# A decoder layer on eight cores: another written order of every engine, and five experts instead of four computed for one sequence at a time

## The edit

`ALONE` goes from 4 to 5: expert 4 is now two units of its own kind (m4 for A, m11 for B) where it had been two joint units. There are still 16 units: before, m0 to m3 alone for A, m4 to m11 joint, m12 to m15 alone for B; after, m0 to m4, m5 to m10, m11 to m15. The loader, which follows the visits, makes 11 loads of an expert where it made 10. The four lists are written anew; the set of other stages in them is the same, but for the 13 filler transposes, which go. The diff, with the parts of the lists ahead of these cut:

```diff
--- before.py
+++ after.py
@@ -47,7 +47,7 @@
 
 
 Unit = namedtuple("Unit", "expert seqs chunks")
-ALONE = 4
+ALONE = 5
 UNITS = [*[Unit(e, (0,), range(EC)) for e in range(ALONE)],
          *[Unit(e, (0, 1), range(h * EC // 2, (h + 1) * EC // 2)) for e in range(ALONE, E) for h in range(2)],
          *[Unit(e, (1,), range(EC)) for e in reversed(range(ALONE))]]
@@ -134,73 +134,73 @@
 
 
 TENSOR_ORDER = """
...
-A.scores1.10 A.scores1.11 B.first0.10 B.first0.11 A.values1.2 B.first0.12 B.first0.13 A.values1.3 B.first0.14 B.first0.15 A.wp0
-A.out1 B.turn0 idle1.0 A.adT1 B.first1.0 B.first1.1 A.wp1 B.first1.2 B.scores0.0 B.scores0.1 B.first1.3 B.first1.4 B.scores0.2
-B.scores0.3 B.scores0.4 B.first1.5 B.scores0.5 B.values0.0 B.scores0.6 B.first1.6 A.h1T B.scores0.7 B.first1.7 A.cqkv0 B.first1.8
-A.cqkv1 B.first1.9 B.first1.10 B.scores0.8 B.values0.1 B.first1.11 B.scores0.9 B.first1.12 B.scores0.10 B.first1.13 A.kpT
-B.scores0.11 B.values0.2 A.qpT B.first1.14 B.first1.15 B.values0.3 A.cs0 B.turn1 A.cs1 A.cs2 A.cs3 B.scores1.0 B.out0 A.cpT0
-A.cpT1 A.cpT2 A.cpT3 B.scores1.1 B.scores1.2 B.scores1.3 A.cpv0 A.cpv1 B.scores1.4 B.scores1.5 B.values1.0 B.scores1.6 A.cpvT
-B.scores1.7 B.scores1.8 B.values1.1 A.caT B.scores1.9 B.scores1.10 B.scores1.11 A.cwo B.adT0 B.values1.2 B.values1.3 B.wp0 A.h2T
-B.out1 m0.up0 m0.up1 m0.up2 B.adT1 A.lg B.wp1 m0.up3 m1.up0 m1.up1 m1.up2 B.h1T m1.up3 B.cqkv0 B.cqkv1 m0.down0 m0.down1 m2.up0
-B.kpT B.qpT m2.up1 B.cs0 B.cs1 m2.up2 B.cs2 B.cs3 B.cpT0 m2.up3 B.cpT1 m1.down0 B.cpT2 B.cpT3 m1.down1 B.cpv0 B.cpv1 m3.up0 B.cpvT
-m3.up1 B.caT m3.up2 B.cwo m3.up3 m2.down0 B.h2T m2.down1 B.lg m4.up0 m4.up1 m3.down0 m3.down1 m5.up2 m5.up3 m4.down0 m4.down1
-m6.up0 m6.up1 m5.down0 m5.down1 m7.up2 m7.up3 m6.down0 m6.down1 m8.up0 m8.up1 m7.down0 m7.down1 m9.up2 m9.up3 m8.down0 m8.down1
-m10.up0 m10.up1 m9.down0 m9.down1 m11.up2 m11.up3 m10.down0 m10.down1 m12.up0 m12.up1 m12.up2 m12.up3 m11.down0 m11.down1 m13.up0
-m13.up1 m13.up2 m13.up3 m12.down0 m12.down1 m14.up0 m14.up1 m14.up2 m14.up3 m13.down0 m13.down1 m15.up0 m15.up1 m15.up2 m15.up3
-m14.down0 m14.down1 m15.down0 m15.down1
...
+B.first0.9 B.first0.10 B.first0.11 A.scores1.11 B.first0.12 A.values1.2 B.first0.13 A.values1.3 B.first0.14 B.first0.15 A.wp0
+A.out1 B.turn0 B.first1.0 B.scores0.0 B.first1.1 B.first1.2 B.scores0.1 A.adT1 B.scores0.2 A.wp1 B.first1.3 B.scores0.3
+B.scores0.4 B.first1.4 B.scores0.5 B.first1.5 B.values0.0 A.h1T B.first1.6 A.cqkv0 A.cqkv1 B.first1.7 B.scores0.6 B.first1.8
+B.first1.9 B.scores0.7 B.scores0.8 B.values0.1 B.scores0.9 A.kpT A.qpT B.first1.10 B.scores0.10 B.scores0.11 B.first1.11 A.cs0
+B.first1.12 B.first1.13 A.cs1 A.cs2 A.cs3 A.cpT0 A.cpT1 B.values0.2 B.first1.14 B.first1.15 A.cpT2 A.cpT3 B.turn1 A.cpv0 A.cpv1
+B.values0.3 B.scores1.0 B.scores1.1 A.cpvT B.scores1.2 B.out0 B.scores1.3 B.scores1.4 A.caT B.scores1.5 A.cwo B.values1.0
+B.scores1.6 B.scores1.7 B.scores1.8 B.values1.1 B.scores1.9 B.scores1.10 B.scores1.11 A.h2T B.adT0 B.values1.2 B.values1.3 A.lg
+B.wp0 B.out1 m0.up0 m0.up1 m0.up2 m0.up3 m1.up0 B.adT1 m1.up1 B.wp1 m1.up2 m1.up3 m0.down0 m0.down1 B.h1T m2.up0 B.cqkv0 B.cqkv1
+m2.up1 m2.up2 m2.up3 B.kpT B.qpT m1.down0 B.cs0 B.cs1 B.cs2 m1.down1 B.cs3 B.cpT0 m3.up0 B.cpT1 m3.up1 m3.up2 B.cpT2 B.cpT3 m3.up3
+B.cpv0 B.cpv1 m2.down0 m2.down1 B.cpvT m4.up0 B.caT m4.up1 B.cwo m4.up2 m4.up3 m3.down0 B.h2T m3.down1 B.lg m5.up0 m5.up1 m4.down0
+m4.down1 m6.up2 m6.up3 m5.down0 m5.down1 m7.up0 m7.up1 m6.down0 m6.down1 m8.up2 m8.up3 m7.down0 m7.down1 m9.up0 m9.up1 m8.down0
+m8.down1 m10.up2 m10.up3 m9.down0 m9.down1 m11.up0 m11.up1 m11.up2 m11.up3 m10.down0 m10.down1 m12.up0 m12.up1 m12.up2 m12.up3
+m11.down0 m11.down1 m13.up0 m13.up1 m13.up2 m13.up3 m12.down0 m12.down1 m14.up0 m14.up1 m14.up2 m14.up3 m13.down0 m13.down1
+m15.up0 m15.up1 m15.up2 m15.up3 m14.down0 m14.down1 m15.down0 m15.down1
 """.split()
...
 VECTOR_ORDER = """
...
-m4.gu B.gt B.eq m3.acc0 m5.hg m5.gu m6.hg m6.gu B.tie B.ahead B.place B.top B.kept B.total B.rtotal m5.acc0 B.weights m5.acc1
-m7.hg m7.gu m8.hg m8.gu m7.acc0 m7.acc1 m9.hg m9.gu m10.hg m10.gu m9.acc0 m9.acc1 m11.hg m11.gu m12.hg m12.gu m11.acc0 m11.acc1
-A.out_mv m13.hg m13.gu m12.acc1 m14.hg m14.gu m13.acc1 m15.hg m15.gu m14.acc1 m15.acc1 B.out_mv A.out B.out
...
+m4.hg m4.gu m3.acc0 m5.hg B.tie B.ahead B.place m5.gu m4.acc0 m6.hg m6.gu B.top m7.hg B.kept B.total m7.gu B.rtotal B.weights
+m6.acc0 m6.acc1 m8.hg m8.gu m9.hg m9.gu m8.acc0 m8.acc1 m10.hg m10.gu m11.hg m11.gu m10.acc0 m10.acc1 m12.hg m12.gu m11.acc1
+m13.hg m13.gu m12.acc1 m14.hg m14.gu A.out_mv A.out m13.acc1 m15.hg m15.gu m14.acc1 m15.acc1 B.out_mv B.out
 """.split()
...
 SCALAR_ORDER = """
...
-B.h1T_sb m1.th B.cqkv_sb B.qpT_sb B.cp0 B.cp1 B.cpT0_sb B.cp2 B.cpT1_sb B.cp3 B.cpT2_sb B.cpT3_sb B.cpv_sb m2.th B.caT_sb B.ss2
-B.h2T_sb B.el m3.th m4.th m5.th m6.th m7.th m8.th m9.th m10.th m11.th m12.th m13.th m14.th m15.th
...
+B.adT_sb1 B.h1T_sb m1.th B.cqkv_sb B.qpT_sb m2.th B.cp0 B.cp1 B.cpT0_sb B.cp2 B.cpT1_sb B.cp3 B.cpT2_sb B.cpT3_sb m3.th B.cpv_sb
+B.caT_sb B.ss2 B.h2T_sb m4.th m5.th B.el m6.th m7.th m8.th m9.th m10.th m11.th m12.th m13.th m14.th m15.th
 """.split()
 GPSIMD_ORDER = """
-A.x_bias A.x_beta B.x_bias B.x_beta A.root1 A.x1_bias A.root2 A.root3 B.root1 B.x1_bias B.root2 B.root3 A.x2_bias B.x2_bias
+A.x_bias A.x_beta B.x_bias A.root1 A.x1_bias A.root2 A.root3 A.x2_bias B.x_beta B.root1 B.x1_bias B.root2 B.root3 B.x2_bias
 A.rs_ms0 A.rs_ms1 A.rstd4 A.sine A.cv B.rs_ms0 A.rms2 A.acc0 B.rs_ms1 B.rstd4 B.sine B.cv B.rms2 B.acc0 A.out_root B.out_root
 """.split()
 
 ORDER = [*TENSOR_ORDER, *VECTOR_ORDER, *SCALAR_ORDER, *GPSIMD_ORDER]
 
-IDLE = {"idle1.0": 13}
+IDLE = {}
 
```

More of the change, by code:

```diff
@@ L136 @@
 TENSOR_ORDER = """
[L137 to L145, removed]
@@ L146 @@
-B.first0.5 A.scores1.6 A.scores1.7 A.adT0 B.first0.6 A.scores1.8 B.first0.7 A.values1.1 B.first0.8 B.first0.9 A.scores1.9
-A.scores1.10 A.scores1.11 B.first0.10 B.first0.11 A.values1.2 B.first0.12 B.first0.13 A.values1.3 B.first0.14 B.first0.15 A.wp0
-A.out1 B.turn0 idle1.0 A.adT1 B.first1.0 B.first1.1 A.wp1 B.first1.2 B.scores0.0 B.scores0.1 B.first1.3 B.first1.4 B.scores0.2
-B.scores0.3 B.scores0.4 B.first1.5 B.scores0.5 B.values0.0 B.scores0.6 B.first1.6 A.h1T B.scores0.7 B.first1.7 A.cqkv0 B.first1.8
@@ L158 @@
-m10.up0 m10.up1 m9.down0 m9.down1 m11.up2 m11.up3 m10.down0 m10.down1 m12.up0 m12.up1 m12.up2 m12.up3 m11.down0 m11.down1 m13.up0
-m13.up1 m13.up2 m13.up3 m12.down0 m12.down1 m14.up0 m14.up1 m14.up2 m14.up3 m13.down0 m13.down1 m15.up0 m15.up1 m15.up2 m15.up3
-m14.down0 m14.down1 m15.down0 m15.down1
+A.xT A.k rows0 A.q A.v A.kf0 rows1 A.ctxT0 A.qf0 B.xT A.ctxT1 B.k A.kv0 A.kv1 B.q A.at0 A.at1 A.xk0 A.xk1 A.atT B.v A.wo B.kf0
+B.qf0 A.xv0 A.xv1 A.x1T A.xv2 A.h0 A.h1 A.h2 A.h3 A.w2_0 A.w2_1 A.w2_2 A.w2_3 B.ctxT0 B.ctxT1 B.kv0 B.kv1 B.xk0 B.xk1 A.x2T B.at0
@@ new lines @@
+B.at1 A.xq0 A.xq1 B.xv0 B.atT A.stack0 B.wo B.xv1 B.xv2 A.stack1 A.first0.0 A.first0.1 A.first0.2 B.x1T A.first0.3 A.first0.4
+A.first0.5 B.h0 A.first0.6 A.first0.7 B.h1 A.first0.8 A.first0.9 B.h2 A.first0.10 A.first0.11 B.h3 A.first0.12 A.first0.13 B.w2_0
+A.first0.14 A.first0.15 B.w2_1 B.w2_2 A.turn0 A.first1.0 B.w2_3 A.first1.1 A.scores0.0 A.scores0.1 A.first1.2 A.first1.3
+A.scores0.2 A.first1.4 A.scores0.3 A.first1.5 A.scores0.4 A.first1.6 A.scores0.5 A.first1.7 A.values0.0 A.first1.8 A.scores0.6
@@ new lines @@
+A.scores0.7 A.first1.9 A.first1.10 A.scores0.8 A.first1.11 A.values0.1 A.first1.12 A.first1.13 A.scores0.9 B.x2T A.scores0.10
+A.first1.14 A.first1.15 B.xq0 B.xq1 A.scores0.11 A.turn1 B.stack0 A.values0.2 A.values0.3 A.scores1.0 A.scores1.1 A.scores1.2
+A.out0 A.scores1.3 A.scores1.4 A.scores1.5 A.values1.0 B.stack1 B.first0.0 B.first0.1 A.scores1.6 A.scores1.7 A.scores1.8
+B.first0.2 A.values1.1 B.first0.3 B.first0.4 A.adT0 B.first0.5 B.first0.6 A.scores1.9 B.first0.7 B.first0.8 A.scores1.10
+B.first0.9 B.first0.10 B.first0.11 A.scores1.11 B.first0.12 A.values1.2 B.first0.13 A.values1.3 B.first0.14 B.first0.15 A.wp0
@@ L176 @@
-A.top A.kept A.total A.rtotal A.weights m0.acc0 B.rca B.ca m2.hg m2.gu m1.acc0 B.x4 B.h2n B.lg_sb B.lmax m3.hg m3.gu m2.acc0 m4.hg
-m4.gu B.gt B.eq m3.acc0 m5.hg m5.gu m6.hg m6.gu B.tie B.ahead B.place B.top B.kept B.total B.rtotal m5.acc0 B.weights m5.acc1
-m7.hg m7.gu m8.hg m8.gu m7.acc0 m7.acc1 m9.hg m9.gu m10.hg m10.gu m9.acc0 m9.acc1 m11.hg m11.gu m12.hg m12.gu m11.acc0 m11.acc1
-A.out_mv m13.hg m13.gu m12.acc1 m14.hg m14.gu m13.acc1 m15.hg m15.gu m14.acc1 m15.acc1 B.out_mv A.out B.out
+A.xT_sb init pd_sb A.v_sb rows1_sb B.xT_sb A.kf_sb A.qf_sb A.kv_sb sel lam0 A.den A.rden A.at_sb B.v_sb lam2 A.sum1 A.xk_lo
@@ new lines @@
+A.stats1 A.mean1 A.dev1 A.x1 B.kf_sb B.qf_sb A.xv_sb A.sum2 A.stats2 A.mean2 A.dev2 A.y A.stats3 A.mean3 B.kv_sb A.x2 B.xk_lo
+B.den B.rden B.at_sb A.xq_lo B.sum1 B.stats1 B.mean1 B.dev1 B.x1 A.mx0.0 A.mx0.1 A.mx0.2 A.mx0.3 A.mx0.4 A.mx0.5 A.mx0.6 A.mx0.7
```

(27 more changed lines are left out.)

## What the kernel has to compute

```python
# x: (16, 112, 256), ctx: (16, 375, 256); float32
x = _layernorm(x + _L0_attn_ref(x, ...))        # linear attention (elu features) and a gelu FFN of 1024
x = _layernorm(x + _L0_xattn_ref(x, ctx, ctx, ...))  # differential attention, 16 heads, over 375 keys
x = _layernorm(x + _L0_ffn_ref(x, ...))         # causal attention (16 heads, 4 kv heads), then experts

def _L0_ffn_ref(...):
    ...
    h = _rmsnorm(x, ln2_w).reshape(-1, HID)
    logits = jnp.einsum('th,eh->te', h, gate_w)
    rprobs = jax.nn.softmax(logits, axis=-1)
    topw, topi = jax.lax.top_k(rprobs, TOPK)     # 2 of 8
    topw = topw / jnp.sum(topw, axis=-1, keepdims=True)
    ...
    for e in range(E):                           # 8 experts, FFN = 512
        g = jax.nn.silu(h @ w1.T) * (h @ w3.T)
        out = out + jnp.einsum('tf,hf->th', g, w2[e]) * wfull[:, e:e + 1]
    return x + out
```

## Where the time went without the edit

| | before |
|---|---|
| time, median of 3 runs | 243.9 us (241.82 to 245.03) |
| the profiled execution | 243.48 us, span 241.2 us on its slowest core, 3 |
| spans of the 8 cores | 236.8 to 241.2 us |
| mean granted TensorE clock, cores 0 to 7 | 0.961 0.954 0.954 0.940 0.955 0.962 0.948 0.961 |
| busy share: TensorE, weight loads, VectorE, ScalarE, GpSimd | 92%, 75%, 54%, 39%, 16% |
| chain that ended last: TensorE, ScalarE, VectorE, issue, GpSimd | 66%, 11%, 10%, 9%, 3% |

### Its profile

How to read it: one execution, slowest core, us unless ns; L and a number is a source line. 1 busy time by engine, 2 the same in 40 slices (tenths; PEclk the granted TensorE clock), 3 DMA queues, 4 the chain that set the end, 5 groups by cost and what they waited for, 6 DMA issues and landing times.

```text
span 241.2 us, 4026 instructions; the slowest of 8 cores (236.8 to 241.2 us)
## 1 busy us (share of the span) xinstructions
PE 221.3 (92%) x1584; PEld 179.9 (75%) x1584; DVE 130.4 (54%) x318; ACT 95.1 (39%) x208; POOL 39.0 (16%) x71
## 2 busy tenths in 40 slices
PE   6999999999989799699969879998899999999992
PEld 6779888978856576465544579776799999999981
DVE  2866362647897547578941345792462543325333
ACT  2261292173487856655697502274220100011000
POOL 8962020120040010212000421200200000000001
PEclk9995699999999979979976997999999999999998
DMA  6999205201579601500000420252400247150001
GB/s 119 213 304 262 91 15 130 52 0 42 138 226 309 266 3 27 234 4 0 3 0 0 149 114 1 58 205 64 200 0 0 82 183 247 36 242 0 0 0 38
DMA packets 10946, 24.46 MB, mean 101 GB/s; under 512 B 1790, under 2 KB 8112, under 8 KB 9648
## 3 DMA queue, kind: packets, MB, share of 16 engines
q1 hardware_dynamic: 10540, 23.83, 31.8%
q10 hardware_dynamic: 388, 0.39, 0.6%
HBM read 21.68 MB, written 0.23 MB: 91 GB/s over the span
## 4 chain that ended last, share of the span: by engine, by line
PE 66%; ACT 11%; DVE 10%; issue 9%; POOL 3%; POOLq 0%; DVEq 0%
PE psum L1155 33%; PE psum L1526 7%; PE psum L1370 5%; PE psum L1394 4%; ACT big L749 4%; PE psum L1407 4%; PE psum L1325 3%; POOL SMX L544 2%; ACT QS L698 2%; ACT QS L705 2%; DVE MX L945 2%; PE psum L1164 2%; PE psum L1180 1%; PE psum L1444 1%; PE psum L1486 1%
## 5 line engine op out<-in xcount | busy, mean ns | idle before, releaser
L945 DVE TENSOR_REDUCE MX<-psum 112x1 f32<-112x375 f32 x64 | 32.7, 543 | 9.2 <-PE psum L1370 8.7
L727 ACT ACTIVATE TH<-psum 128x448 f32<-128x448 f32 x16 | 8.7, 542 | 53.5 <-PE psum L1155 53.5
L1127 DVE SCALAR_TENSOR_TENSOR HG<-TH,psum 128x448 f32<-128x448 f32 x16 | 9.9, 620 | 36.4 <-ACT TH L727 36.4
L1155 PE MATMUL psum<-H2T,FF_RAW 128*128 128x112 f32 (+1 forms) x192 | 29.5, 313 | 0.0
L1155 PEld LDWEIGHTS psum<-H2T,FF_RAW 128*128 128x128 f32 x192 | 28.7, 203 | 0.7 <-ACT H2T L770 0.3
L716 ACT ACTIVATE STAGE<-psum 125x448 f32<-125x448 f32 x48 | 23.9, 542 | 11.2 <-PE psum L1394 10.6
L1370 PE MATMUL psum<-KS,QS 128*112 128x376 f32 x64 | 23.2, 413 | 0.7 <-ACT QS L705 0.4
L1155 PE MATMUL psum<-H2T,LATE_RAW 128*128 128x112 f32 (+1 forms) x128 | 20.8, 315 | 0.0
L1155 PEld LDWEIGHTS psum<-H2T,LATE_RAW 128*128 128x128 f32 x128 | 19.7, 191 | 1.1 <-issue 0.7
L1394 PE MATMUL psum<-QS,KS 128*125 128x448 f32 x48 | 18.8, 455 | 1.6 <-ACT QS L705 1.0
L544 POOL TENSOR_TENSOR SMX<-SMX,MHALF 112x8 f32<-112x8 f32 (+1 forms) x6 | 8.3, 1386 | 58.2 <-DVE SMX L985 50.7
(11 more groups left out here) (212 smaller groups left out, 391.0 us busy)
## 6 DMA issues: line engine op xcount, KB each, us to landing
FF_RAW<-in_w13P SPq DMA_DIRECT2D x6, 1024.0 KB, 6.0
LATE_RAW<-in_w13P SPq DMA_DIRECT2D x3, 1024.0 KB, 6.0
...
```

The lines of the kernel that those rows point to most:

```text
L945: dve.tensor_reduce(MX[:, G * g + j:G * g + j + 1], MB[u][c][h % 2][0:S, 0:SK], AX, ALU.max, negate=True).then_inc(mx, 1)
L1127: dve.scalar_tensor_tensor(HG[q % 2][:], TH[q % 2][:], 1.0, gate, ALU.add, ALU.mult).then_inc(hg_sb, 1)
L1155: ins = pe.matmul(o, l, r, start=(t == 0), stop=(t == len(parts) - 1))
```

## Measured

The edit saved 3.0% of the run time.

| | before | after |
|---|---|---|
| time, median | 244.26 us (4 runs, 241.82 to 245.03) | 236.72 us (4 runs, 236.12 to 239.97) |
| ratio after / before | | 0.9697, 95% interval 0.9652 to 0.9742 |
| profiled execution | 243.48 us | 236.80 us |
| spans of the 8 cores | 236.8 to 241.2 us | 228.8 to 235.0 us |
| granted TensorE clock, mean of a core | 0.940 to 0.962 | 0.963 to 1.000 |

The account below looks back on a forecast made before the run. TensorE was taken to set the end, running expert units without a gap from the last routing product. 243.9 - 1.9 (fifth expert alone) - 0.7 (new order) = 241.3 us, with 8 in 10 between 236.0 and 246.5.

Parts of the forecast that it names:

- a gain of over 2%: Whole kernel: the outcome of being faster by over 2%, given a chance of 0.24; within 2% had 0.67.
- step 1: First 140 us: the new order moves the clock dips more than it removes them; 0.7 us gained.
- step 2: Expert units around the last join: tail 4.2 us less, join pushed back about 2.3 us, net 1.9 us gained.
- The shorter tail: Behind the last join: two joint units go, one unit alone comes, 9.52 - 5.30 = 4.22 us less.
- The push: Ahead of the join: of the added unit's 5.30 us, waits of 2.99 us could fill; about 2.3 us delay it.
- the prices of the units: TensorE expert units: joint 3.03 us up and 1.73 down, alone 3.57 and 1.73.
- the eleventh load of an expert: Weight loads: eleven expert loads for ten are no new limit, each having units ahead to hide behind.
- a slower kernel: Whole kernel: the outcome of being slower by over 2%, given a chance of 0.09.
- The strongest counter-case: Without 13 filler transposes and with new waits, two 6 us stretches at 0.50 clock, nothing absorbed: 251.0 us.

## Looking back

### Why the prediction had the direction right and missed the size

**The main cause.** The kernel gained 7.5 us (244.26 to 236.72), of which the prediction saw 2.6, since it gave the new order of the first 140 us only 0.7 us; a gain of over 2% had 0.24. That order alone, with four experts as before, took 238.4 to 239.3 us in three runs (ratio 0.980 in the later two): 4.9 us. Put on last, on top of five experts alone in the old order, it brought 3.2 us (ratio 0.983 to 0.9697). What it changes is TensorE's granted clock. Summing (1 - clock) x 6 us over the windows of 6 us up to 222 us, a core gave away 10.2 us to the lower clock before (mean of eight), and 3.4 and 3.2 us in two profiled executions with that order. It does not shorten the work or the waits: where the clock was nearly full anyway, the two orders take nearly the same. Four core spans of the kernel before at a mean clock of 0.991 took 232.7 to 232.9 us, and two with the new order and four experts at 0.995 took 232.0 and 232.1; by the line below, 0.004 of clock is 0.6 us. What a microsecond given away costs is shown by two cores of the new kernel, which run the same program: one gave away nothing and took 228.8 us, the other 8.6 and took 235.0, so 6.2 / 8.6 = 0.72 us each. A line through all 24 core spans of the new kernel has 1.6 us for each 0.01 of mean clock, 0.7 us for each given away. For 6.8 to 7.0 us less that makes 4.9 to 5.0 us by the pair, an estimate; 4.9 were measured on the slowest core and 4.3 to 4.6 on the median one. Of 160 core spans of the kernel before, 2 had a mean clock of 0.99 or above; of 24 after the change, 11.

**Failed step 1: "the order moves these dips more than it removes them", priced at 0.7 us.** It removes them. The argument was that the arithmetic stays the same and the softmax chains stay serial. But the amount of work does not fix the dips; its order changes them. One group shows it: with A's 32 instructions of 34 columns put back to their earlier place, close together, and all else new, all eight cores fell to 1.2 GHz somewhere at 18 to 30 us (two of eight do in the new kernel), the median core took 232.6 instead of 230.7 us and the kernel 238.0 instead of 236.6. This group is some 1.4 us of the gain. Which moves brought the rest, in the dips at 84, 102 and 120 us, was not separated, and stays open.

**Failed step 2: the fifth expert alone, forecast at 1.9 us, with 2.3 of the added unit's 5.30 us pushing the join back.** The shorter tail was right: 4.2 us were forecast, and from B's routing product to the end the trace has 62.4 us instead of 66.7, so 4.3. The push was mis-sized. On two cores that gave nothing to the clock, one with four experts (232.0 us) and one with five (228.8 us), both with the new order ahead, the routing product came 1.15 us later, not 2.3, so the fifth expert is worth 3.2 us where the clock is full. Waits of 3.63 us were filled, not 2.99, and shorter gaps besides. The sum also left out that expert work in a wait keeps the clock. Before, six of eight cores dipped behind the wait for VectorE at about 141 us (the window of 144 to 150 us had 0.72 on the slowest core); with five experts behind the old order, none did. The prediction had priced that dip at 1.7 us and gave the unit in front of it nothing for it. There the units with their new order were worth 4.2 us (239.48 against 243.69). Put on last, with the new order already ahead of them, they brought 2.5 us (ratio 0.9799 to 0.9697) on the slowest core, near the forecast, while the median core gained 4.0 us.

**Right:** the prices of the units (3.03, 3.57 and 1.73 us, to 0.01 us the same), that the eleventh load of an expert costs nothing (on cores 1 and 3 of the profiled execution no wait of TensorE names a load of an expert), and that a slower kernel was unlikely (0.09).

**The strongest counter-case, "without the fillers the clock falls more often",** did not come: taking the 13 fillers out of the kernel before left its time as it was (ratio 1.0008, 0.9974 to 1.0041). The clock fell a little more, as the case had it (mean of the cores 0.948 instead of 0.953), with 1.3 us more given away in the profiled execution, not two stretches of 6 us at half the clock.

**The sum of the parts.** The units alone (4.2 us) and the order alone (4.9 us) make 9.1, more than the 7.5 of the whole. The time is that of the slowest of eight cores; the median core gained 3.6 us by the units, 4.3 to 4.6 by the order and some 8.5 by both (230.7 us against 239.0 to 239.4), near the sum. After the change some cores still dip; in the profiled execution two of them do so three times, at 18 to 30, 66 to 78 and 96 to 108 us, and they set the time: 235.0 us where the median core takes 230.1.

**The clock, and the Trainium skill.** With A's products of 34 columns put back close together, core 3 ran at 1.00 (2.4 GHz) from 12 to 18 us and at 0.50 (1.2 GHz) from 18 to 24, and TensorE counted as busy for 5.60 us of the first window and all of the second. The Trainium skill, "TensorE: Matmul & The Clock Gate", Part 1, has the same two states, half and full rate, and says that the gate is set by how busy the engine has lately been. The trace agrees in the two states; that the order of the same work can decide it is what the run with these products put back showed. The same section calls the window that is watched "free-running". That fits cores that run one program and fare differently, but no run here shows it. Late transfers don't part those cores: core 0 waited 0.73 us for the transfer of ctx and core 4 0.78 us, and both kept the clock at 18 to 30 us, while core 1 waited 0.53 us and lost it. Why core 1 and not core 4 stays open.
